# Weight casts and projection steps spread evenly over an attention stage on eight cores

**Profiler page.** How to read it: one execution, slowest core, us unless ns; L and a number is a source line. 1 busy time by engine, 2 the same in 40 slices (tenths; PEclk the granted TensorE clock), 3 DMA queues, 4 the chain that set the end, 5 groups by cost and what they waited for, 6 DMA issues and landing times.

```text
span 1973.5 us, 42947 instructions; the slowest of 8 cores (1935.5 to 1973.5 us)
## 1 busy us (share of the span) xinstructions
PE 1715.9 (87%) x15720; PEld 978.0 (50%) x15720; DVE 724.1 (37%) x1304; ACT 1362.4 (69%) x1540; POOL 348.9 (18%) x382
## 2 busy tenths in 40 slices
PE   4888998844998997979999998878879999999995
PEld 4664454422455454445445454333356666666652
DVE  4652444422344343225244344224701212342223
ACT  4767999843999997979999999996653332233220
POOL 1110001041100001000000000000140443444335
PEclk9889999976999998989999999999989999999998
DMA  8974534463336428994342425722485776566642
GB/s 215 241 184 60 85 47 70 76 43 3 71 76 103 87 44 97 109 124 75 60 87 45 86 45 130 182 54 86 160 292 168 235 227 209 196 209 227 196 143 102
DMA packets 58078, 244.06 MB, mean 124 GB/s; under 512 B 13680, under 2 KB 14064, under 8 KB 54416
## 3 DMA queue, kind: packets, MB, share of 16 engines
q0 software_dynamic: 25584, 138.07, 37.1%
q1 hardware_dynamic: 31712, 102.79, 16.7%
q10 hardware_dynamic: 576, 0.36, 0.1%
HBM read 295.55 MB, written 106.07 MB: 204 GB/s over the span
## 4 chain that ended last, share of the span: by engine, by line
PE 74%; issue 9%; DVE 7%; ACT 7%; DMA 2%; another core or an unknown queue 1%; DVEq 0%; ACTq 0%; POOL 0%; POOLq 0%; SPq 0%
PE acc L870 20%; PE sc L859 13%; PE zp L671 13%; PE yp L684 12%; PE fb L771 7%; PE fb L776 5%; ACT P L1064 4%; DVE stA L1297 1%; DVE stB L1298 1%; PE fb L786 1%; ACT rt L1075 1%; DMA xt<-xseq 1%; PE fb L736 1%; DMA tokid<-tok_c 1%; DVE rt L1371 1%
## 5 line engine op out<-in xcount | busy, mean ns | idle before, releaser
L1064 ACT ACTIVATE P<-sc,negm 128x1024 bf16<-128x1024 f32 x1024 | 1070.3, 1128 | 130.5 <-PE sc L859 70.2
L870 PE MATMUL acc<-P,V 64*128 64x512 bf16 x4096 | 637.4, 381 | 84.6 <-issue 52.9
L859 PE MATMUL sc<-QT,KT 64*128 64x512 bf16 x2048 | 411.5, 383 | 82.3 <-issue 44.7
L870 PEld LDWEIGHTS acc<-P,V 64*128 64x128 bf16 x4096 | 224.4, 94 | 205.4 <-issue 123.7
L671 PE MATMUL zp<-xeT,w1r 128*128 128x288 bf16 x2048 | 291.7, 288 | 13.7 <-ACT xeT L965 7.4
L976 ACT ACTIVATE hT<-zp,small 128x288 bf16<-128x288 f32 (+2 forms) x256 | 120.1, 469 | 244.3 <-PE zp L671 233.5
L859 PEld LDWEIGHTS sc<-QT,KT 64*128 64x128 bf16 x2048 | 124.5, 94 | 322.6 <-issue 290.0
L684 PE MATMUL yp<-wo,hT 128*128 128x512 bf16 x1088 | 271.5, 379 | 0.0
L671 PEld LDWEIGHTS zp<-xeT,w1r 128*128 128x128 bf16 x2048 | 200.8, 98 | 109.1 <-issue 16.1
L589 POOL DMA_DIRECT2D w1bf<-w_c x128 | 61.9, 492 | 921.4 <-ACT P L1064 836.4
L771 PE MATMUL fb<-xnT,wqkv 64*128 64x512 bf16 x1344 | 209.3, 379 | 0.0
(11 more groups left out here) (137 smaller groups left out, 1278.2 us busy)
## 6 DMA issues: line engine op xcount, KB each, us to landing
w1bf<-w_c POOLq DMA_DIRECT2D x128, 512.0 KB
w1r<-w1bf SPq DMA_DIRECT2D x128, 512.0 KB
xt<-xseq SPq DMA_DIRECT2D x32, 512.0 KB, 6.6
xb_scr<-xnf POOLq DMA_DIRECT2D x16, 512.0 KB, 8.5
wo2bf<-wo_c POOLq DMA_DIRECT2D x8, 1024.0 KB, 62.2
wo<-wo2bf SPq DMA_DIRECT2D x8, 1024.0 KB, 27.8
res_scr<-rt SPq DMA_DIRECT2D x16, 512.0 KB
xn_scr<-xnf POOLq DMA_DIRECT2D x16, 256.0 KB, 7.1
```

Of the source, the lines that this page charges most:

```text
L859: ins = te.matmul(sc[n % 2][:, h * 512:(h + 1) * 512], KT[g % 2][h * 64:(h + 1) * 64, c * 128:(c + 1) * 128], QT[g % 2][h * 64:(h + 1) * 6 ...
L870: return te.matmul(acc[h][:, :], V[(n // 128) % 2][lo:lo + 64, c * 192 + h * 64:c * 192 + h * 64 + 128], P[n % 6][lo:lo + 64, h * 512:(h + ...
L1064: se.activation(out=P[n % 6][:, :], in_=sc[n % 2][:, :], func=AF.Exp, bias=negm[g % 2][:, :], scale=0.125).then_inc(s_P, 1)
```

**Starting point.**

| what | us |
|---|---|
| times of 3 runs | 1974.92, 2018.76, 2174.73 (median 2018.76) |
| the profiled execution | 1975.09 |
| its slowest core's span (core 7) | 1973.5 |
| first to last start of the exponential, L1064 | 158.9 to 1358.4 |
| ScalarE busy with it (1024 of them) | 1070.3 |
| ScalarE idle before it | 130.5 |

**Task.**

```python
def _L0_attn_ref(x, ...):            # 16 heads of 64, D = 1024
    Q, K, V = proj(Wq, bq), proj(Wk, bk), proj(Wv, bv)
    attn = softmax(einsum('bhqd,bhkd->bhqk', Q, K) / sqrt(64))
    out = einsum('bhqk,bhkd->bhqd', attn, V) ...
    out = relu(out @ Wo + bo)
    return normalized(out)
def _L0_ffn_ref(x, ...):             # 8 experts, 1024 -> 4096 -> 1024
    expert_idx = argmax(softmax(x @ Wr.T))
    inter = gelu(x @ W1[e] + b1[e])  # e: the expert of the row
    y = inter @ Wo + bo + x
    return layernorm(y) * gamma + beta
xn = layernorm(x)                    # x is (4, 4096, 1024)
return x + _L0_attn_ref(xn, ...) + _L0_ffn_ref(xn, ...)
```

**Change tried.** It does two things. `fill_plan` sets one or two steps per chunk by a running credit, at the lowest constant rate at which all steps fit in 124 chunks, with one chunk left out after each pair; before, it set two steps per chunk and left two chunks out after most pairs. And the casts of W1 go one at a time, one wait on `s_P` for each, every 7 chunks; two pieces of Wo2 (now 16 of half the size) stand among the 16 of W1 in each group, and Wo goes in four pieces in group 2.

```diff
     seq = groups_fill(g + 1)
-    plan = [[] for _ in range(128)]
-    at = 0
+    runs = []
     for i in range(0, len(seq), 2):
         two = tuple(seq[i:i + 2])
         kind = two[0][0]
         for part in range(n_parts(kind)):
-            n = n_steps(kind)
             for phase in range(2):
-                for u in range(0, n, 2):
-                    plan[at] = [(two, part, phase, v) for v in range(u, min(u + 2, n))]
-                    at += 1
-
-        at += 1 if kind in ("NQ", "NK") else 2
-    assert at <= 128
-    return plan
+                runs += [(two, part, phase, u) for u in range(n_steps(kind))]
+
+        runs.append(None)
+
+    def spread(rate):
+        plan, at, credit = [[] for _ in range(128)], 0, 0.0
+        for n in range(124):
+            credit = min(credit + rate, 3.0)
+            if at < len(runs) and runs[at] is None:
+                at += 1
+                continue
+            while at < len(runs) and runs[at] and credit >= 1 and len(plan[n]) < 2:
+                if plan[n] and plan[n][-1][:3] != runs[at][:3]:
+                    break
+                plan[n].append(runs[at])
+                at += 1
+                credit -= 1
+        return plan, at >= len(runs) - 1
+
+    rate = 1.0
+    while not spread(rate)[1]:
+        rate += 0.01
+    return spread(rate)[0]
...
-            sy.wait_ge(s_wo2c, 16 * 8)
-            for c in range(8):
-                sy.dma_start(out=wo2[:, c * 4096:(c + 1) * 4096], in_=wo2bf[c]).then_inc(s_wo2, 16)
+            sy.wait_ge(s_wo2c, 16 * 16)
+            for c in range(16):
+                sy.dma_start(out=wo2[:, c * 2048:(c + 1) * 2048], in_=wo2bf[c]).then_inc(s_wo2, 16)
...
-            done = 0
             for g in range(NP):
                 if g + 2 < NP:
 
                     ge.wait_ge(s_F, pos_last[g] + 1)
                     load_w(g + 2)
-                for c in range(16):
-                    if c % 4 == 0:
-                        ge.wait_ge(s_P, 128 * g + 8 * c + 1)
-                    cast_w1(done)
-                    done += 1
+                for c in range(18):
+
+                    ge.wait_ge(s_P, 128 * g + 7 * c + 1)
+                    if c % 9 == 8:
+                        ge.dma_start(out=wo2bf[2 * g + c // 9], in_=wo2_h[2 * g + c // 9]).then_inc(s_wo2c, 16)
+                    else:
+                        cast_w1(16 * g + c - c // 9)
+                    if g == 2 and c % 4 == 3:
+                        if c == 3:
+                            ge.wait_ge(s_xbs[0], 16 * 8)
+                            ge.wait_ge(s_xbs[1], 16 * 8)
+                            ge.wait_ge(s_rt, 16)
+                        lo = 2048 * (c // 4)
+                        ge.dma_start(out=wo[:, lo:lo + 2048], in_=wo_h[:, lo:lo + 2048]).then_inc(s_wo, 16)
                 if g == 1:
                     ge.wait_ge(s_dst, 1)
                     ge.wait_ge(s_fl, 32)
@@ -607,14 +629,6 @@
                             ge.indirect_dma_start(
                                 out=table, out_offset=bass.IndirectOffsetOnAxis(desti[:, tt:tt + 1], 0),
                                 in_=tokid[:, tt:tt + 1], in_offset=None).then_inc(s_prm, 16)
-                if g == 3:
-                    for c in range(8):
-                        ge.dma_start(out=wo2bf[c], in_=wo2_h[c]).then_inc(s_wo2c, 16)
-                if g == 2:
-                    ge.wait_ge(s_xbs[0], 16 * 8)
-                    ge.wait_ge(s_xbs[1], 16 * 8)
-                    ge.wait_ge(s_rt, 16)
-                    ge.dma_start(out=wo[:, :], in_=wo_h[:, :]).then_inc(s_wo, 16)
...
-            te.wait_ge(s_wo, 16)
+            te.wait_ge(s_wo, 16 * 4)
```

More of the change, by code:

```diff
@@ L108, in build @@
     w1_h = nc.dram_tensor("w1_c", [NE * 16, 128, 2048], F32, kind="ExternalInput").ap()
-    wo2_h = nc.dram_tensor("wo2_c", [8, 128, 4096], F32, kind="ExternalInput").ap()
+    wo2_h = nc.dram_tensor("wo2_c", [16, 128, 2048], F32, kind="ExternalInput").ap()
     bo_h = nc.dram_tensor("bo_b", [128, D], F32, kind="ExternalInput").ap()
@@ L119, in build @@
     w1bf = nc.dram_tensor("w1bf", [NE * 16, 128, 2048], BF16, kind="Internal").ap()
-    wo2bf = nc.dram_tensor("wo2bf", [8, 128, 4096], BF16, kind="Internal").ap()
+    wo2bf = nc.dram_tensor("wo2bf", [16, 128, 2048], BF16, kind="Internal").ap()
     perm_g = nc.dram_tensor("perm_g", [NPASS * NSLOT, 1], I32, kind="Internal").ap()
@@ L942, in _ @@
             n = te.value_load(npi[0:1, 0:1])
-            te.wait_ge(s_wo2, 16 * 8)
+            te.wait_ge(s_wo2, 16 * 16)
             te.wait_ge(s_ob, 16)
@@ L1439 @@
     wo2_c = np.ascontiguousarray(
-        Wo2.reshape(8, 4, 128, 1024).transpose(0, 2, 1, 3).reshape(8, 128, 4096))
+        Wo2.reshape(16, 2, 128, 1024).transpose(0, 2, 1, 3).reshape(16, 128, 2048))
     b1_t = np.ascontiguousarray(
```

**Outcome.** Faster: a run takes 2.4% less time than it did.

| | before | after |
|---|---|---|
| median of 4 runs, us | 1999.05 | 1930.41 |
| lowest and highest, us | 1974.92, 2174.73 | 1928.08, 2049.14 |
| span of the slowest core in the profiled execution, us | 1973.5 (core 7) | 1928.4 (core 4) |

The ratio of after to before is 0.976, 95% interval 0.9729 to 0.9791: faster. The medians include slower executions (2018.76 and 2174.73 before; 2049.14 after, with the cores of one die at a granted clock of 0.87 to 0.89), and the ratio leaves these out.

The account below looks back on a forecast made before the run. Attention was taken as bound by ScalarE's exponentials, except where TensorE falls behind. The sum was 1975 - 38 (steps) - 31 (Wo2 row 26, dips 5) + 4 (late Wo2 load) = 1910 us, range 1868 to 1962 us.

Parts of the forecast that it names:

- 38 us for the projection steps: Attention: spreading the projection steps lets ScalarE keep nearer its own pace; up to 56 us possible, 38 us taken.
- 26 us for the row of Wo2 casts: Attention, 750 to 800 and 850 to 900 us: removing eight Wo2 casts in a row recovers 26 of 28 us.
- 5 for smaller dips: Attention: 5 us more from smaller dips in ScalarE's busy time behind the groups of four casts.
- the two that I counted: Windows 750 to 800 and 850 to 900 us, ScalarE busy 32.7 and 36.9 of 50 us, priced at 28 us.
- 32.3 us with a margin: Attention: about 32.3 us for 32 chunks in group 7's rhythm, against 34.4 us among projection steps.
- 28 stretches: Attention: stretches of 32 chunks, each gaining up to 2 us from the spread steps, 56 us in all.
- about three steps in two chunks: Attention's new step plan: TensorE then needs about 1.95 us for two chunks and ScalarE 2.0.
- a risk of 1 us per pair: Attention: waits for VectorE's copies cost 1 us at each of about 98 pairs; part of a rival ending about 1985 us.
- The scatter of the routing tables: Attention, 400 to 500 us: the longest hole, with both engines standing still, stays; nothing counted.
- The late load of Wo2: Near attention's end: Wo2's load starts later and shares the DMA engines with the output projection; 4 us charged.

**Why the prediction was right, and which term of it was not.**

The kernel before took about 1975 us, 1910 us was forecast (1868 to 1962), and about 1930 us was measured, a ratio of 0.976. The direction and the range hold. The sum held a term that was far too large, 38 us for the projection steps, and one that was too small, 26 us for the row of Wo2 casts. Luck had a part in the forecast of more than 2%: without the 38 us the same sum gives 1948 us, 1.4% less than before.

**Main cause: the row of Wo2 casts is gone.** The forecast was 26 us for it, and 5 for smaller dips. In groups 3 and 4 of attention (a group is 128 chunks), where eight casts of Wo2 had been issued in a row, the mean over the cores fell from 306.2 to 273.4 us, by 33 us; the slowest core went from 308.5 to 273.4. Groups 5 and 6 of the old kernel are a control inside one trace: the same work and the same W1 casts, no Wo2, and 275.3 us. So the row cost about 31 us in the kernel before, and the new kernel's groups 3 and 4 cost what its groups 5 and 6 do (273.4 and 273.3).

The mechanism is that TensorE ran out of instructions. Its program comes in packets of 16 KB, 256 instructions, on a DMA queue of its own (q8), over the same DMA engines as the casts. Behind the row these packets came about 14 us apart, and TensorE needs one in 10.1 us on average. From 730 to 900 us the 8 cores show 37 pauses of TensorE of over 2.5 us. All 37 begin where TensorE has executed exactly what had been fetched, and end within 1.6 us of the next packet's end; the kernel after has none there. An average of one packet in 14 us is too few for any order of the same instructions, so the new order of the steps by itself could not have closed these holes (an estimate from the two distances). I had predicted the hole from ScalarE's busy time (32.7 and 36.9 us of 50) without knowing its cause. The size came out larger because the forecast left out the window between the two that I counted, in which ScalarE was busy 44.8 us of 50, 4 us less than elsewhere. No run put the row back in the new kernel, so this is shown by comparison of groups within the two traces and not by an experiment.

Of the 5 us for smaller dips little was seen: groups 5 and 6 gained 2.0 us in the mean of the cores, about 1 of it from the steps (next item).

**The projection steps: forecast 38 us, seen 3 to 4.** This step failed by a factor of ten. The forecast was that spread steps would let ScalarE run at its own pace, 1.00 us a chunk, where TensorE held it to 1.08. A group without any hole took 137.1 us before and takes 136.6 after, in both cases 128 chunks with 172 steps; seven groups make 3.5 us. GpSimd's timeline shows it, here in the kernel before on core 7, issues of four casts 128 chunks apart (1193.28 - 1056.17 = 137.1), then 32 chunks apart in group 7, where there are no projection steps:

```profile
1056.17 1.93 POOL L589 DMA_DIRECT2D w1bf<-w_c  x4 [32.13 <-ACT P L1064]
...
1193.28 1.92 POOL L589 DMA_DIRECT2D w1bf<-w_c  x4 [32.23 <-ACT P L1064]
...
1262.64 1.92 POOL L589 DMA_DIRECT2D w1bf<-w_c  x4 [31.14 <-ACT P L1064]
1295.50 1.92 POOL L589 DMA_DIRECT2D w1bf<-w_c  x4 [30.94 <-ACT P L1064]
```

The same timeline in the kernel after, core 4, two issues that are 128 chunks apart (894.94 - 758.39 = 136.6):

```profile
758.39 0.49 POOL L614 DMA_DIRECT2D wo2bf<-wo_c  x1 [6.78 <-ACT P L1078]
...
894.94 0.49 POOL L614 DMA_DIRECT2D wo2bf<-wo_c  x1 [6.72 <-ACT P L1078]
```

Two things in the estimate were wrong.

First, the bound. I took 1.00 us for each of 32 chunks of group 7, 32.3 us with a margin, from four exponentials in a row. But 1295.50 - 1262.64 = 32.9 us pass for 32 chunks even there, since once in 32 chunks TensorE waits until VectorE has copied the accumulators. The most to be had was 34.3 - 32.9 = 1.4 us, 40 us over 28 stretches, and not 56.

Second, and more, the plan. I wrote that the change leaves about three steps in two chunks. `fill_plan` can be worked through. With 172 steps to place in 124 chunks, 15 of them left out between the 16 pairs of a group, an even spread would have 1.6 steps in each chunk that is left. Yet credit goes on growing in the chunk left out, up to 3, so each pair begins with a burst: for a K pair the new order is 2, 2, 2, 2, 1, 2, 2, 1, 2 and one empty chunk, where it was eight times 2 and two empty ones. A group has 69 chunks with two steps after and 80 before. TensorE's pace with two steps, 1.08 us, still sets the rhythm in most of these. Eleven chunks fewer at 0.08 us would be 0.9 us per group (an estimate), and 0.5 was seen; the new wait of the next item can account for a part of the rest.

**One empty chunk less between pairs costs a little.** The forecast named this as a risk of 1 us per pair. Waits of TensorE, first the kernel after from 700 to 1100 us (core 4), then the kernel before from 905 to 1200 us (core 7); us in total, times, longest:

```profile
PE acc L884 <- DVE stB L1312: 8.7, 12, 0.9
PE sc L873 <- issue: 6.8, 35, 0.4
PE fb L800 <- DVE V L1180: 1.9, 8, 0.3
PE sc L873 <- ACT P L1078: 1.3, 6, 0.2
PE fb L790 <- DVE KT L1177: 0.2, 1, 0.2
```

```profile
PE sc L859 <- ACT P L1064: 8.4, 33, 0.4
PE acc L870 <- DVE stB L1298: 4.4, 9, 0.5
PE sc L859 <- issue: 3.5, 17, 0.4
```

Before, no projection step waited for a copy in this stretch; after, steps wait 9 times, 0.2 to 0.3 us each. The risk is real and small. The wait for the accumulators' copies also grew, from 0.5 to 0.7 us each. What an order without bursts would bring no run shows; group 7's rhythm bounds it, at 136.6 - 4 * 32.9 = 5 us per group.

**The scatter of the routing tables: nothing counted, about 4 us seen.** The forecast kept this hole as it was, and it did stay, but it moved from group 1 to group 2 (groups 1 and 2 together 330.4 us before and 326.4 after, mean of the cores). On the slowest cores it went from 343.2 to 335.3. The spread over the cores is 318.6 to 343.2 before and 316.8 to 335.3 after, and since the slowest core sets the time, a part of the 45 us is which core was hit how hard. Two clean groups take 273.3, so 44 to 62 us remain in this hole, by core.

Only a part of it is want of instructions. Timeline of TensorE in the kernel after, core 4:

```profile
496.77 0.40 PE L785 MATMUL fb<-xnT,wqkv 64*128 64x512 bf16 x2
509.43 0.61 PE L785 MATMUL fb<-xnT,wqkv 64*128 64x512 bf16 x2 [12.26 <-issue]
```

DMA traffic of that core, 434 to 507 us and then 507 to 509 us:

```profile
q0 software_dynamic: 1392, 1.59, 53.3%
q14 instruction: 1, 0.01, 0.4%
q1 hardware_dynamic: 42, 0.00, 0.1%
...
q0 software_dynamic: 16, 0.26, 119.6%
q8 instruction: 1, 0.02, 3.7%
q1 hardware_dynamic: 16, 0.00, 0.8%
```

In 73 us not one packet of q8 came through; the next one started at 507.1 and TensorE went on at 509.43, after 12.26 us. But most of the pauses of this hole are others: of 68 over 2.5 us between 400 and 530 us in the two traces, 16 begin where a fetched packet has been used up, and 9 of these end within 1.7 us of a packet's end. Of the other 52, 35 end at the wait for `s_X` (L913 before, L927 after), a semaphore that only TensorE's own matmuls raise. The longest of them, kernel before, core 6:

```profile
413.10 1.09 PE L870 MATMUL acc<-P,V 64*128 64x512 bf16 x4
413.95 0.67 PE L859 MATMUL sc<-QT,KT 64*128 64x512 bf16 x2
460.01 1.04 PE L870 MATMUL acc<-P,V 64*128 64x512 bf16 x4 [45.39 <-remote]
```

The matmul that raises `s_X` ended at 414.2 us, and the trace has the semaphore's count at 459.9; ScalarE and VectorE went on at 459.9 and 459.8 too. In between GpSimd issued 26 of the 32 scatters, and the DMA engines were busy 2% of the time, so full DMA engines do not explain it on this core. What held the counts back is open.

**The late load of Wo2: forecast 4 us, seen 4 in the mean, by luck.** From the last exponential to the end the cores took 614.8 us before and 618.6 after (615.1 and 622.3 on the slowest). The forecast's reason was that the load would share the DMA engines with the output projection. But the output projection kept its time: on every core the FFN's first matmul comes 77.6 to 77.8 us after the last exponential in both kernels. The loss lies in the FFN's first 50 us, as these windows of the kernel after show (core 4, from that first matmul):

```profile
1384.00:1434.00 50.00, 37.70 (x273) 27.45 (x272) 0.00 (x0) 19.73 (x36) 22.49 (x15) 0.90 0.91 277
1434.00:1484.00 50.00, 49.63 (x331) 32.29 (x338) 7.29 (x17) 15.00 (x29) 4.42 (x5) 1.00 0.51 157
```

and the first window of the kernel before (core 7):

```profile
1436.00:1486.00 50.00, 43.58 (x319) 31.48 (x320) 0.00 (x0) 21.98 (x40) 22.49 (x15) 0.94 0.88 302
```

TensorE is busy 37.7 us where it had 43.6. It waits 4.2 us for W1's first tiles there where it waited 0.7, and 8.1 us for ScalarE's results where it waited 2.1. The load of Wo2 was issued from 1218 us before, and from 1305.3 to 1316.8 us after, ahead of W1's tiles on the same queue. Its last piece landed 20.3 us after its issue at the latest, at 1337 us, 47 us before the FFN's first matmul (1383.8). So the load was over when the loss came, and what caused the loss is open.

The sum as seen: on the mean of the cores attention is 40 us shorter (of which Wo2's row 33, the scatter and Wo's groups 4, the rest 3 to 4) and the part behind it 4 us longer. Between the slowest cores, 7 before and 4 after, it is 45.1: groups 3 and 4 bring 35.1, groups 1 and 2 7.9, the other groups 6.6, the prologue 2.7, and the part behind attention takes 7.2 back.

**What to carry to other kernels.**

A long unrolled program feeds its engines over the same DMA engines as the data. Where the busiest engine's idle time is put down to "issue", look at the instruction queue's packets beside the bulk traffic before changing the order of instructions: if 256 instructions, or a multiple, lie between the ends of two pauses, as here, the engine has run dry. Break long rows of transfers up. Before pricing an even spread, write out the sequence that the scheduler gives and count the crowded slots: here 80 became 69, and not 0.

**What was unexpected of the hardware.**

TensorE's pauses during bulk traffic have a rhythm of their own: 16 KB instruction packets 14.1 us apart while casts queued at 95% of the DMA engines' time, against 10.1 us on average where TensorE had what it needed, though each packet itself took only 0.9 to 1.9 us. The casts' own packets of 32 KB took 4.7 us each there (median, 750 to 800 us) and 2.4 us where no row queued (1060 to 1100), so the distance is that of three of them; no run here shows whether that is more than chance. The Trainium skill, DMA: Bandwidth & Descriptors, section Queues, rings and completion order, says that a DMA engine takes turns between its queues packet by packet, where a packet is typically 9 to 17 descriptors and is drained whole. How many descriptors of a cast stood ahead of a fetch is not to be seen in these traces, so they neither bear that rule out nor contradict it.
